# Node scores, table store and score-row scatters inside the last projection's stage

### What does this kernel compute?

```python
x = x + gnn(layernorm(x), edges, W1..W3)            # three graph convolutions
xn = layernorm(x)
h = (xn @ W_gat).reshape(M, HEADS, NUM_EXPERTS)     # 16 features a node
a_src = (h * att_src).sum(-1)                       # node scores, 4 + 4
a_dst = (h * att_dst).sum(-1)
e = leaky_relu(a_src[src] + a_dst[dst], 0.2)        # per edge
alpha = segment_softmax(e, dst)
agg = segment_sum(h[src] * alpha, dst) + b_gat
scores = layernorm(agg).reshape(M, HEADS, NUM_EXPERTS).mean(1)
x = x + top2_gated_mlp(xn, scores)                  # 4 experts
```

### Which lines change?

The score stage is gone. `project` takes three functions: after each group of blocks VectorE makes the scores of the group before, SyncE stores that group's part of `table2` straight from `node_feat`, and GpSimd scatters its seven blocks of score rows. The scatters and the wait for them leave the attention stage. `bn_aggr` moves from `norm_stats` to right behind each block's `bn_stats` in the last convolution. `SO` is 7, `G7` is 7, `TW` is 20, `H` is 4.

```diff
@@ norm_stats
-                    for n in range(NB):
-                        last = dve.bn_aggr(mv[:, n, :], stats[:, n, :])
-                    dve_step.done(last, dve)
+                    if not summarised:
+                        for n in range(NB):
+                            last = dve.bn_aggr(mv[:, n, :], stats[:, n, :])
+                        dve_step.done(last, dve)
@@ project
+                if scatter_group:
+                    @block.gpsimd
+                    def _(pool):
+                        at_first = pool.to_reg(P * S2 - 1)
+                        for k in range(G7):
+                            pool.wait_ge(scored, k + 1)
+                            scatter_group(pool, k, at_first, scattered)
+                        pool.wait_ge(scattered, 16 * NB)
...
                     for k in range(G7):
+                        if send_group and k:
+                            sp.wait_ge(scored, k)
+                            send_group(sp, k - 1, sent)
...
                     sp.wait_ge(left, 16 * G7)
+                    if send_group:
+                        sp.wait_ge(scored, G7)
+                        send_group(sp, G7 - 1, sent)
+                        sp.wait_ge(sent, 16 * G7)
...
                             rows_of_block(dve, k * SO + u, o_ring[:, u, :]).then_inc(rows_ready, 1)
+                        if score_group and k >= 1:
+                            dve.wait_ge(ended, k * SO)
+                            score_group(dve, k - 1).then_inc(scored, 1)
...
+                    if score_group:
+                        dve.wait_ge(ended, G7 * SO)
+                        score_group(dve, G7 - 1).then_inc(scored, 1)
@@ last_layer_by_bf16_matrix
-                            dve.bn_stats(stats[:, n, :], to).then_inc(read, 1)
+                            do(dve.bn_stats(stats[:, n, :], to))
+                            dve.bn_aggr(mv[:, n, :], stats[:, n, :]).then_inc(read, 1)
@@ after the projection
-        project("_gat", normed, HE, features, transposed_too=xT_dram, weights=Wg, load_more=load_gat)
...
-                for s in range(2):
-                    dve_step.done(dve.tensor_tensor(prod, node_feat[:, :, 0:HE],
-                                                    att[:, s:s + 1, :].to_broadcast([P, NB, HE]), ALU.mult), dve)
-                    dve_step.done(dve.tensor_reduce(node_feat[:, :, HE + H * s:HE + H * s + H],
-                                                    prod.rearrange("p n (h e) -> p n h e", h=H), AX.X, ALU.add), dve)
-                dve.tensor_copy(packed, node_feat[:, :, 0:TW]).then_inc(packed_ready, 1)
...
-                sp.dma_start(table2.rearrange("(b p) f -> p b f", p=P), packed).then_inc(stored, 16)
-                sp.wait_ge(stored, 16)
+        prod = place([2 * SO, HE])
+
+        def score_group(dve, k):
+            cut = slice(k * SO, (k + 1) * SO)
+            for s in range(2):
+                dve_step.done(dve.tensor_tensor(prod[:, s * SO:(s + 1) * SO, :], node_feat[:, cut, 0:HE],
+                                                att[:, s:s + 1, :].to_broadcast([P, SO, HE]), ALU.mult), dve)
+            for s in range(2):
+                last = dve.tensor_reduce(node_feat[:, cut, HE + H * s:HE + H * s + H],
+                                         prod[:, s * SO:(s + 1) * SO, :].rearrange("p n (h e) -> p n h e", h=H), AX.X, ALU.add)
+                if s == 0:
+                    dve_step.done(last, dve)
+            return last
+
+        def send_group(sp, k, sent):
+            sp.dma_start(table2.rearrange("(b p) f -> p b f", p=P)[:, k * SO:(k + 1) * SO, :],
+                         node_feat[:, k * SO:(k + 1) * SO, 0:TW]).then_inc(sent, 16)
+
+        def scatter_group(pool, k, bound, scattered):
+            for n in range(k * SO, (k + 1) * SO):
+                pool.indirect_dma_start(
+                    out=spread[:, :], out_offset=bass.IndirectOffsetOnAxis(ap=first_row[:, n:n + 1], axis=0),
+                    in_=node_feat[:, n, TW:TW + H], in_offset=None,
+                    bounds_check=bound, oob_is_err=False).then_inc(scattered, 16)
+
+        project("_gat", normed, HE, features, transposed_too=xT_dram, weights=Wg, load_more=load_gat,
+                score_group=score_group, send_group=send_group, scatter_group=scatter_group)
@@ attention and MLP stage
             def _(pool):
-                at_first = pool.to_reg(P * S2 - 1)
-                for n in range(NB):
-                    pool.indirect_dma_start(
-                        out=spread[:, :], out_offset=bass.IndirectOffsetOnAxis(ap=first_row[:, n:n + 1], axis=0),
-                        in_=node_feat[:, n, EW:EW + H], in_offset=None,
-                        bounds_check=at_first, oob_is_err=False).then_inc(pay_out, 16)
                 bound = pool.to_reg(NP - 1)
...
                 fetch(0, 0)
-                sp.wait_ge(pay_out, 16 * NB)
                 sp.dma_start(a_dst_of, spread.rearrange("(p c) f -> p c f", c=S2)).then_inc(spread_in, 16)
```

More of the change, by code:

```diff
@@ L1063, in gnn_moe_kernel, with project @@
         assert SO == GB and src_u_at + 2 * GB * D <= second_cols
-        def project(tag, rows_of_block, width, finish, transposed_too=None, weights=None, in_parts=False, load_more=None):
+        def project(tag, rows_of_block, width, finish, transposed_too=None, weights=None, in_parts=False, load_more=None, score_group=None,
+                    send_group=None, scatter_group=None):
             with stage_of() as block:
@@ L1073, in project @@
                     sem(n) for n in ("first_made", "rest_made", "second_made", "third_made"))
+                scored, scattered = sem(f"scored{tag}"), sem(f"scattered{tag}")
                 def group(t, g):
                     return t[:, g * GB:(g + 1) * GB, :]
+                if scatter_group:
[6 more added lines that the diff above has]
+                        pool.wait_ge(scattered, 16 * NB)
                 @block.sync
@@ L1507, in program @@
                             last = dve.bn_stats(stats[:, n, :], acc[:, n, :])
+                        do(last)
+                        for n in range(NB):
+                            last = dve.bn_aggr(mv[:, n, :], stats[:, n, :])
                         do(last)
@@ L1688, in features @@
             return act.copy(node_feat[:, bass.ds(n, 1), 0:HE].rearrange("p a f -> p (a f)"), got)
-        project("_gat", normed, HE, features, transposed_too=xT_dram, weights=Wg, load_more=load_gat)
[L1693 to L1700, removed]
-                for s in range(2):
-                    dve_step.done(dve.tensor_tensor(prod, node_feat[:, :, 0:HE],
-                                                    att[:, s:s + 1, :].to_broadcast([P, NB, HE]), ALU.mult), dve)
-                    dve_step.done(dve.tensor_reduce(node_feat[:, :, HE + H * s:HE + H * s + H],
-                                                    prod.rearrange("p n (h e) -> p n h e", h=H), AX.X, ALU.add), dve)
-                dve.tensor_copy(packed, node_feat[:, :, 0:TW]).then_inc(packed_ready, 1)
-            @block.sync
-            def _(sp):
-                sp.wait_ge(packed_ready, 1)
-                sp.dma_start(table2.rearrange("(b p) f -> p b f", p=P), packed).then_inc(stored, 16)
-                sp.wait_ge(stored, 16)
@@ L1787, in gnn_moe_kernel @@
             stored = [sem(f"stored{b}") for b in range(SLOTS)]
-            (pay_out, spread_in, vec_in, far_ready, far_turned, far_combined, far_brought, far_used) = (sem(n) for n in (
-                "pay_out", "spread_in", "vec_in", "far_ready", "far_turned", "far_combined", "far_brought", "far_used"))
+            (spread_in, vec_in, far_ready, far_turned, far_combined, far_brought, far_used) = (sem(n) for n in (
+                "spread_in", "vec_in", "far_ready", "far_turned", "far_combined", "far_brought", "far_used"))
             (raw_ready, exp_ready, chunk_done) = (sem(n) for n in ("raw_ready", "exp_ready", "chunk_done"))
```

### What does the profiler show before the change?

How to read it: one execution, slowest core, us unless ns; L and a number is a source line. 1 busy time by engine, 2 the same in 40 slices (tenths; PEclk the granted TensorE clock), 3 DMA queues, 4 the chain that set the end, 5 groups by cost and what they waited for, 6 DMA issues and landing times. The chain is left out here.

```text
span 6537.3 us, 110635 instructions
## 1 busy us (share of the span) xinstructions
PE 4898.5 (75%) x39613; PEld 3947.2 (60%) x39614; DVE 2835.2 (43%) x7426; ACT 2228.6 (34%) x3239; POOL 2284.7 (35%) x2286
## 2 busy tenths in 40 slices
PE   6447777747899999889999987999947999940000
PEld 5424444436788888778888876888844566520000
DVE  8856666657677777644334432111121111101116
ACT  1135565623434443444343344333311332310000
POOL 0010000000244544325454430000017777777761
PEclk9965555556999999999999999999968999975555
DMA  0024334331322232232332224333332222241114
GB/s 15 15 70 172 162 157 177 157 124 44 88 79 76 79 81 76 65 87 76 79 80 78 76 66 140 114 114 118 116 77 46 53 58 62 47 119 17 17 44 126
DMA packets 295039, 563.56 MB, mean 86 GB/s; under 512 B 81568, under 2 KB 202142, under 8 KB 287885
## 3 DMA queue, kind: packets, MB, share of 16 engines
q1 hardware_dynamic: 216926, 514.14, 24.4%
q0 software_dynamic: 75440, 31.86, 3.9%
q10 hardware_dynamic: 2304, 12.58, 0.5%
HBM read 315.30 MB, written 243.46 MB: 85 GB/s over the span
## 5 line engine op out<-in xcount | busy, mean ns | idle before, releaser
L1304 PE MATMUL psum<-arena 128*128 128x256 bf16 x21609 | 2488.6, 273 | 103.8 <-ACT arena L1320 103.8
L1304 PEld LDWEIGHTS psum<-arena 128*128 128x128 bf16 x21609 | 2070.6, 98 | 344.1 <-ACT arena L1320 108.2
L692 POOL DMA_INDIRECT sorted<-arena x1024 | 1023.3, 999 | 2478.6 <-POOLq L690 1477.0
L1825 POOL DMA_INDIRECT arena<-table,arena x1024 | 1078.5, 1053 | 311.9 <-issue 311.9
L1320 ACT COPY arena<-arena 128x1568 bf16<-128x1568 bf16 x588 | 867.0, 1499 | 525.5 <-PE psum L1304 339.5
L989 ACT CAST arena<-psum 128x1568 f32 x392 | 574.3, 1465 | 425.5 <-PE psum L975 425.5
L968 PE MATMUL psum<-arena 128*128 128x196 bf16 x3136 | 617.9, 354 | 0.7 <-DVE arena L942 0.7
L1889 DVE COPY arena<-arena 128x4 f32<-128x4 f32 x16 | 3.0, 185 | 993.4 <-DMA arena<-table,arena 993.4
L656 DVE TENSOR_TENSOR arena<-psum,arena 128x392 f32<-128x392 f32 x128 | 72.5, 567 | 817.9 <-PE psum L615 817.9
L968 PEld LDWEIGHTS psum<-arena 128*128 128x128 bf16 x3136 | 354.8, 122 | 114.5 <-DVE arena L942 0.8
L939 DVE TENSOR_TENSOR arena<-arena 128x1024 bf16<-128x1024 bf16 x392 | 271.4, 692 | 336.6 <-PE psum L968 335.3
(11 more groups left out here) (322 smaller groups left out, 5101.7 us busy)
## 6 DMA issues: line engine op xcount, KB each, us to landing
arena<-adjacency SPq DMA_DIRECT2D x588, 392.0 KB, 3.3
adjacency<-arena SPq DMA_DIRECT2D x49, 3136.0 KB, 8.9
y_dram<-arena SPq DMA_DIRECT2D x196, 128.0 KB, 1.7
arena<-y_dram SPq DMA_DIRECT2D x28, 896.0 KB, 11.5
table<-arena SPq DMA_DIRECT2D x21, 896.0 KB
sorted<-arena POOLq DMA_INDIRECT x1024
arena<-table,arena POOLq DMA_INDIRECT x1024, 2.4
sums<-arena ACTq DMA_DIRECT2D x16, 768.0 KB, 3.4
```

Of the source, the lines that this page charges most:

```text
L692: pool.indirect_dma_start(out=rows[:, :], out_offset=bass.IndirectOffsetOnAxis(ap=row_u[:, r:r + 1], axis=0), in_=stage[:, r, :], in_offse ...
L1304: last = pe.matmul(to, cells_bf[:, s_ * NB + c, :], part[:, c, :], start=c == 0 and i == 0, stop=c == NB - 1 and i == 2)
L1825: pool.indirect_dma_start(out=slot_of(i)[:, r, 0:EW], out_offset=None, in_=table2[:, :], in_offset=bass.IndirectOffsetOnAxis(ap=idx2_all[: ...
```

### What were the times without the change?

| | before |
|---|---|
| median of 3 runs | 6543.31 us |
| profiled execution, and its span | 6539.14 us, 6537.3 us |
| busy share PE / DVE / ACT / POOL | 75% / 43% / 34% / 35% |
| first scatter of score rows (POOL) | 4863.78 us |
| first gather (POOL) | 4927.47 us |
| 1,024 gathers: busy, idle before them | 1078.5 us, 311.9 us, all "issue" |

### What happened to the run time?

New time over old: 0.991, so faster.

The time falls from 6543.36 us to 6482.54 us (medians of four runs each; 6541.57 to 6543.66 before, 6477.21 to 6486.73 after): 60.8 us, a ratio of 0.991 with a 95% interval of 0.9898 to 0.9922. The forecast was 6,481 us.

The account below looks back on a forecast made before the run. GpSimd was taken to bound the kernel: first scores at 4794 us plus 63.7 us of scatters and about 4 us put the first gather at 4862, 65 us sooner; less 3 us, this gave 6,481 us, range 6,464 to 6,497.

Parts of the forecast that it names:

- an earlier first gather moves the end by as much: GpSimd's 1,024 back-to-back gathers: whatever starts the first one earlier should move the kernel's end by the same amount; 65 us sooner.
- The rival: TensorE's MLP: its earlier start brought the gain, so holding it back returns about 45 us, to 6525 us or more; no chance given.
- the scatters do not quite fit beside the projection: GpSimd beside the projection: seven scatters take 9.1 us, about one group's time, so it runs without pause from the first scores.
- the forecast's sum: GpSimd before the first gather: 63.7 us for 49 scatters, 1.30 us each, added to first scores at 4794 us.
- room for the small score operations: VectorE in the projection: 5.88 us idle before each group's seven rows, so the small score operations were expected to fit.
- The step that placed the first scores at 4794 us: After the first group's multiplication: first scores at 4797 us, made 4794 by moving 49 aggregations (3.33 us) under the matrix stage.
- The step that gave the last landing and the change of stage 4 us: Between the last scatter and first gather: about 4 us, estimated below the 11.55 us wait that includes a whole store.
- The 3 us held back from the gain: Projection stage: 3 us taken off for scatters slowed beside VectorE and transposed stores queued behind the table's pieces.
- The feared drag by VectorE: Scatters beside VectorE: if all took three times 1.30 us, 127 us added, 6,608 us; chance of slower 0.02.

### Why was the prediction right in sum, and where its terms were not?

The main cause is that GpSimd's queue sets the end and now starts its 1,024 gathers 61.33 us sooner. Measured from the first normalised block, so that what varies ahead of it drops out, the first gather came 139.61 us later before the change, 129.12 us with the score stage folded in but the scatters left in front of the gathers, and 80.71 us with both. So 48.4 us came from hiding the scatters beside the projection and 10.5 us from removing the score stage with its store and barrier. The 10.5 us are what was left after a projection that took 1.5 us longer: 59.21 us from the first block to the end of the last products with the score stage folded, 57.74 before. The remaining 2.4 us of the 61.33 are an earlier first block: 1.3 us behind the convolution's stage, where the aggregations were moved out, and 1.1 us because that stage itself ended earlier in the changed kernel's profile, which is within the difference between runs. In whole runs, the kernel with only the score stage folded took 6530.26 us, the full change 6482.54 us.

- The forecast held that an earlier first gather moves the end by as much. It did: 61.33 us at the first gather, 62.09 us at the gather behind the 1,024, 60.8 us in the medians. The rival, that the earlier start of the MLP on TensorE brings the gain, was tested by holding the MLP back by 31 of the 43 us it had gained and leaving the gathers alone: 6479.20 us, no slower.
- It held that the scatters do not quite fit beside the projection and run without a pause. Right: 0.30 us between any two, 62.44 us from the first to the end of the last, against 63.7 us in the forecast's sum, while the last scores were done 11.5 us before the last scatter ended. It was right by a narrow margin, as two groups of scores were ready only 0.9 and 1.0 us before GpSimd came to them. Because they do not quite fit, hiding the scatters gave 48.4 us and not 63.7: the first gather comes 80.71 us behind the first block, and with the scatters put back the next stage's first GpSimd work comes at 65.44 us, so about 15 us still stand out.
- It read from the profile before that VectorE idles 5.88 us before each group's seven rows, room for the small score operations. That holds for three of the seven groups; before two others VectorE idled 2.50 and 3.36 us, with another 1.46 and 1.21 us in the middle of the group, and the first two ran as one. The conclusion stood all the same: a group of scores cost 1.15 us.
- The step that placed the first scores at 4794 us, 3.33 us earlier for the moved aggregations, was mis-sized: the first scatter came at 4796.71. Moving the aggregations made the first block only 1.33 us earlier (15.24 us behind the convolution's stage before, 13.91 after), since the shorter stage started 2 us later, for a cause that stays open. Then the first group's 28 products took 5.99 us at a granted clock of 0.50, the 1.2 GHz level; before the change they took 3.23 us, in a stretch of 8 us with a mean of 0.71, partly at 2.4 GHz. In both cases TensorE had idled some 24 us before its transposes, and in the groups behind the first the products took 3.2 to 3.7 us or 6.0 us in either kernel. With the aggregations put back the first gather lay 94.28 us behind the convolution's stage, with them moved 94.62: worth nothing in these two profiles, which differ in that clock too.
- The step that gave the last landing and the change of stage 4 us was too small: 6.99 us. With SyncE in place of GpSimd waiting for the landing it was still 5.57 us. With no scatters to land at that point, in the kernel with only the score stage folded, VectorE waited only 4.34 us from its last scores to the next stage.
- The 3 us held back from the gain, for scatters slowed beside VectorE and for transposed stores queued behind the table's pieces, were not needed for either: a scatter took 975 ns on average in its new place, 995 ns in the old, and ScalarE waited 5.0 us in all for transposed stores, 5.3 before. The feared drag by VectorE, which would have made the change slower, did not appear beside the instructions that run there (below).

So the first scores came 2.7 us later than forecast, even with the 1.1 us by which this profile was ahead, and the landing with the change of stage cost 3.0 us more. Against these 5.7 us stood 1.3 us of shorter scatters and the 3 us held back. The forecast of 6,481 us met 6482.54 for the right main reason, but its agreement to 2 us is partly luck: misses of opposite sign cancelled.

### What carries over to other kernels?

Where one queue issues back to back to the end, look for what stands in front of it in program order and can be issued earlier, beside a stage in which that queue is idle; its price is then not its own length but only what sticks out behind the host stage. Check by distances inside the trace that the gain at the first instruction of that queue arrives at its last. A stage that loses 3 us of work may start later, as here, and meet another clock: small terms of that kind are not worth a place in the sum before they are measured.

### What was not expected of the hardware?

GpSimd's queue ran ahead of what the profile shows it issuing. In the run that held the MLP back, a semaphore increment placed behind the 48th gather let SyncE load the scattered rows at 4918.37 us, when 36 gathers had begun by the profile:

```profile
4918.37 0.38 SPq L1999 DMA_DIRECT2D arena<-spread  x1
```

```profile
4917.31 0.99 POOL L1854 DMA_INDIRECT arena<-table,arena  x1 [0.30 <-issue]
```

The marker was passed 12 gathers early, about 16 us at 1.30 us each.

A scatter or gather took longer beside some VectorE instructions and not beside others. In the changed kernel, beside four scans of 1,024 elements (2.2 us each), four gathers took 1.82 to 1.88 us, and beside four operations of 1,024 elements with two tensor inputs, 8.08 us together, one took 5.70 us:

```profile
4893.30 1.82 POOL L1853 DMA_INDIRECT arena<-table,arena  x1 [0.30 <-issue]
...
4906.94 5.70 POOL L1853 DMA_INDIRECT arena<-table,arena  x1 [0.31 <-issue]
```

Beside the normalisations, which read one tensor, scatters took 0.97 us as when nothing ran. Beside the pairs of score products, which have two tensor inputs but take 0.6 us a pair, they took 0.97 us too, all six that ran beside one; here such a pair and its scatter:

```profile
4837.53 0.58 DVE L1726 TENSOR_TENSOR arena<-node_feat,arena 128x112 f32<-128x112 f32 x2 [5.58 <-ACT node_feat L1717]
```

```profile
4837.78 0.97 POOL L1741 DMA_INDIRECT spread<-node_feat,arena  x1 [0.30 <-issue]
```

The Trainium skill, page "SBUF — State Buffer", section "SBUF: two separate sides", says that VectorE and GpSimd share a pair of ports as an exclusive lock: whichever starts first, an operation of GpSimd or one of VectorE in a 2-port mode or (against a GpSimd operation that reads SBUF) with two inputs in SBUF, holds the pair for its whole length. The gathers that stretched to 1.82 to 5.70 us beside the long operations with two inputs agree with it; the scatters at 0.97 us beside the short score products show no such wait. No run here changed only the instruction beside a gather, so that the ports are the cause is not shown.

In all four profiles with the aggregations moved, the first 28 products took 5.99 to 6.00 us, in the two with them in place 3.23 and 3.46 us. What raised the clock in those two, 3 us into TensorE's work after a slightly longer idle time (24.8 us against 23.7 to 24.0), stays open, and with it whether the moved aggregations had a part in it.
